# Cross-attention, two layers: the last unit column by column

## The chip, the cores and the metric

The kernel runs on one core of a Trainium2 chip. The metric is the device time of one execution in microseconds (us); the median of three runs is given. A core has a matrix engine (TensorE, PE in the rows), three elementwise engines (VectorE is DVE, ScalarE is ACT, GpSimd is POOL), and SyncE (SP), which issues the transfers here. Each engine works through its own list of instructions in order and waits at semaphores for the others.

## The reference, cut to what matters

Two layers of the same block follow each other; the output of the first is the input `emb` of the second. There are 32 batches, 224 rows of `emb` of width 512, and 750 rows of `latent` of width 256.

```python
q = emb @ Wq + bq;  k = latent @ Wk + bk;  v = latent @ Wv + bv
w = softmax((q @ k.T) / sqrt(512), axis=1)     # over the 224 rows of emb
x = w @ v + emb
out = (x - mean(x)) * rsqrt(var(x) + 1e-6) * gamma + beta
```

The softmax runs over the rows of `emb`, so it is taken for each of the 750 rows of `latent` by itself.

## The kernel before

A **unit** is one layer of one batch: unit u has layer u % 2, and `Unit(LAST)` is unit 65 (layer 1 of batch 31). Unit 64 does not exist, so the unit in front of the last on the engines is unit 63 (layer 1 of batch 30). A turn of the loop works on two units at once and on parts of the units before and after them; `turn` in each engine's block lists what the engine does, and that list is the order of the engine. The first and last turns are written out, the ones between run in a loop.

The 750 rows of `latent` are six **columns** of 125 (`MC`, `MP`), the 224 rows of `emb` two **halves** of 112 (`TH`, `TP`). For one unit:

- TensorE makes the scores of two columns at a time into one of two banks (`score_product`, L562 to L567). VectorE adds a row to each column of 125x224, takes the maximum over the 224, and puts the shifted scores into `probs` (`score_max`, L970).
- ScalarE takes the exponential and its sum, three columns in a row (`exps`, L745). VectorE inverts three sums (`invert_sum`, L978), and ScalarE multiplies three columns by them (`normalise`, L754).
- TensorE multiplies `probs` with the raw context: `o_product` (L586) takes one half l of the 256 context features with all six columns, then the other. An fp32 product is two passes of the engine, so there are 24 passes in all. GpSimd adds the six columns (`sum_thirds`, `sum_two`, `sum_probs`, L1155 to L1173), and two more small products of that sum make `r` (L592), which stands behind o in the same bank.
- ScalarE and VectorE split o into a high and a low part (`o_hi` L765, `o_lo` L984), and TensorE multiplies both with Wv (`pv_product`, L612 to L617, two halves of six passes).
- VectorE: `residual` (L1002, x + r times bv), `add_pv` (L1012), `half_moments` (L1018), `moments` (L1026), `add_eps` (L1032). GpSimd: `inverse_deviation` (L1179, both halves at once). VectorE: `shift` (L1039). ScalarE: `standardise` (L778). GpSimd: `scale` (times gamma, L1198) and `add_beta` (L1209). SyncE stores the unit.
- For the last unit alone VectorE does gamma and beta instead of GpSimd (`finish`, L1048 and L1050), and each half is stored by itself (`store`).

In the order before, unit 63's `shift` stands between unit 65's maxima on VectorE, its `standardise` between unit 65's two groups of exponentials on ScalarE, and its `scale` and `add_beta` ahead of unit 65's sums on GpSimd.

Of the kernel before, what the change touches and what calls it, by code (L numbers as in the profile page):

```python
# [87 lines left out]
def build_xattn(nc, x, ctx, weights, out):  # L88
# [16 lines left out]
    with ExitStack() as stack:  # L105
# [145 lines left out]
        ln_done = sem("ln_done")  # L251
        last_zg_done = sem("last_zg_done")
# [41 lines left out]

# [123 lines left out]
        def _(pe):  # L419
# [150 lines left out]
            def o_product(u, l):  # L570
                if not u.real:
                    return
# [23 lines left out]
            def pv_product(u, h):  # L596
                if not u.real:
                    return
# [19 lines left out]
                ins.then_inc(pv_ready, 1)  # L618

# [35 lines left out]
            turns(pe, turn)  # L655

        @block.scalar
        def _(act):
# [80 lines left out]
            def exps(u, half):  # L740
                if not u.real:
                    return
# [5 lines left out]

            def normalise(u, half):
                if not u.real:  # L750
                    return
# [6 lines left out]
            def o_hi(u, l):  # L758
                if not u.real:
                    return  # L760
# [6 lines left out]
            def standardise(u, h):  # L767
                if not u.real:
                    return
# [55 lines left out]
            turns(act, turn)  # L825

        @block.vector
        def _(dve):
# [127 lines left out]
            def score_max(u, c):  # L957
                if not u.real:
                    return
# [12 lines left out]

            def invert_sum(u, half):
                if not u.real:
                    return
# [4 lines left out]
            def o_lo(u, l):  # L980
                if not u.real:
# [5 lines left out]
            def residual(u, h):  # L987

                if not u.real:
                    return  # L990
                if h == 0:

                    dve.wait_ge(oT_hi_done, u.n(m=2, add=R_HALF - 1))
# [8 lines left out]
                dve.scalar_tensor_tensor(out=y[0:TP, u.par, h, :], in0=bv_row[0:TP, u.layer, :], scalar=r_psum[:, h:h + 1],  # L1002
# [3 lines left out]
            def add_pv(u, h):  # L1006

                if not u.real:
# [5 lines left out]
            def half_moments(u, h):  # L1014
                if not u.real:
# [4 lines left out]
            def moments(u, h):  # L1020

                if not u.real:
# [4 lines left out]

            def add_eps(u):
                if not u.real:
# [4 lines left out]
            def shift(u, h):  # L1034

                if not u.real:
# [5 lines left out]
            def finish(u, h):  # L1042

                dve.wait_ge(z_done, u.n(m=2, add=h - 1))

                dve.wait_ge(stored[u.slot], u.turns(16, -16))
                o = y_out[0:TP, u.slot, h, :]
                dve.tensor_tensor(o, z[0:TP, u.layer, h, :], gamma_row[0:TP, u.layer, :], ALU.mult).then_inc(last_zg_done, 1)  # L1048
                dve.wait_ge(last_zg_done, h + 1)
# [207 lines left out]
```

## Time and profile before

| what | value |
|---|---|
| median of 3 runs | 1048.97 us (1046.97 to 1050.87) |
| the profiled execution | 1046.14 us |
| its span, first to last instruction | 1044.2 us |
| busy: TensorE, VectorE, ScalarE, GpSimd | 96%, 84%, 64%, 54% of the span |

The rows below come from the profile of that one execution. A timeline row gives the start, the time that the instruction (or a run of like ones, x the count) took, the engine, the line, and what it writes and reads; in brackets stands how long the engine was idle before it and who ended that. All starts are us from the beginning of the span.

### The profile page before, as it was taken

To read this page: it belongs to the slowest core of one execution; us is meant where nothing else is said; L and a number is where in the kernel's file an instruction comes from. 1 tells how busy PE (TensorE), PEld (TensorE's weight loads), DVE (VectorE), ACT (ScalarE), POOL (GpSimd) and SP (SyncE) were. 2 spreads that over 40 slices of the span, in tenths; PEclk is the share of its full clock that TensorE was granted. 3 is DMA by queue.
4 is the path that set the end of the run, shared out by engine and by line. 5 is a ranking of instruction groups with operands and counts; after the bars stand their busy time and mean duration, and the time that the engine had idled before them with its cause. 6 is when DMAs were issued, how large, how long until landed. Compare 5 with 4: busy or idle time off the path is not lost.

```text
span 1044.2 us, 23852 instructions
## 1 busy us (share of the span) xinstructions
PE 999.7 (96%) x6928; PEld 936.8 (90%) x6928; DVE 873.3 (84%) x2607; ACT 667.8 (64%) x1873; POOL 564.0 (54%) x517
## 2 busy tenths in 40 slices
PE   6688999999999999999999999999999999999984
PEld 4577999999999999999999999999999999999973
DVE  3676888888988988898988888898898888888864
ACT  1335667766676677666666766767667667676643
POOL 0031556566555565665556556555565565555653
PEclk8998999999999999999999999999999999999997
DMA  8853444444454444444544443445444434453101
GB/s 170 178 127 58 88 103 96 99 93 85 98 111 94 103 99 99 88 87 99 112 94 102 96 101 82 93 101 112 94 97 101 98 78 99 105 113 78 48 18 36
DMA packets 384828, 100.07 MB, mean 96 GB/s; under 512 B 318352, under 2 KB 368400, under 8 KB 384784
## 3 DMA queue, kind: packets, MB, share of 16 engines
q1 hardware_dynamic: 381952, 98.21, 44.0%
q10 hardware_dynamic: 2832, 1.32, 0.7%
q8 instruction: 22, 0.36, 0.1%
q14 instruction: 22, 0.18, 0.1%
HBM read 84.81 MB, written 14.68 MB: 95 GB/s over the span
## 4 chain that ended last, share of the span: by engine, by line
PE 87%; DVE 3%; issue 2%; SPq 2%; ACT 2%; POOL 2%; DMA 1%; ACTq 0%; POOLq 0%; DVEq 0%
PE oq_bank L586 26%; PE score_bank L562 8%; PE score_bank L563 7%; PE score_bank L567 7%; PE pv_bank L617 5%; PE oq_bank L538 5%; PE pv_bank L612 5%; PE pv_bank L613 5%; PE oq_bank L533 5%; PE oq_bank L534 5%; PE t_bank L498 2%; PE oq_bank L592 2%; PE t_bank L515 1%; SPq L353 1%; PE pv_bank L454 1%
## 5 line engine op out<-in xcount | busy, mean ns | idle before, releaser
L586 PE MATMUL oq_bank<-probs,raw 125*128 125x224 f32 x1536 | 316.4, 356 | 4.2 <-ACT probs L754 4.2
L586 PEld LDWEIGHTS oq_bank<-probs,raw 125*128 125x128 f32 x1536 | 284.2, 192 | 6.0 <-issue 3.3
L745 ACT ACTIVATE probs<-probs,neg_max 125x224 f32<-125x224 f32 x384 | 180.6, 472 | 145.7 <-DVE neg_max L970 145.7
L1155 POOL TENSOR_TENSOR psum<-probs 125x672 f32<-125x672 f32 x64 | 103.2, 1612 | 297.0 <-ACT probs L754 296.9
L562 PE MATMUL score_bank<-qT_hi,cT_hi 128*125 128x224 f32 x768 | 199.7, 286 | 4.1 <-ACT cT_hi L702 3.1
L563 PE MATMUL score_bank<-qT_hi,cT_lo 128*125 128x224 f32 x768 | 189.2, 273 | 0.0
L754 ACT ACTIVATE probs<-probs,rsum 125x224 f32<-125x224 f32 x384 | 153.2, 472 | 10.3 <-DVE rsum L978 9.1
L1198 POOL TENSOR_TENSOR y_out<-z,gamma_row 112x512 f32<-112x512 f32 x62 | 93.2, 1524 | 118.2 <-ACT z L778 118.2
L562 PEld LDWEIGHTS score_bank<-qT_hi,cT_hi 128*125 128x125 f32 x768 | 145.5, 189 | 8.9 <-issue 3.5
L567 PE MATMUL score_bank<-qT_lo,cT_hi 128*125 128x224 f32 x768 | 146.9, 273 | 0.0
L563 PEld LDWEIGHTS score_bank<-qT_hi,cT_lo 128*125 128x125 f32 x768 | 145.7, 190 | 0.0
L970 DVE CUSTOM_DVE_ANT_0 probs<-score_bank,d_row 125x224 f32<-125x224 f32 x384 | 139.0, 380 | 4.8 <-PE score_bank L567 2.9
L533 PE MATMUL oq_bank<-xT_hi,A_hi 128*128 128x224 f32 x512 | 122.1, 277 | 0.6 <-ACT xT_hi L717 0.5
L1002 DVE SCALAR_TENSOR_TENSOR y<-bv_row,oq_bank,x 112x512 f32<-112x512 f32 x128 | 106.7, 855 | 19.1 <-ACT oT_hi L765 19.1
L534 PE MATMUL oq_bank<-xT_hi,A_lo 128*128 128x224 f32 x512 | 122.0, 276 | 0.0
L567 PEld LDWEIGHTS score_bank<-qT_lo,cT_hi 128*125 128x125 f32 x768 | 115.0, 189 | 0.1
L778 ACT ACTIVATE z<-y,nmr,rstd 112x512 f32<-112x512 f32 x128 | 97.0, 806 | 15.6 <-DVE nmr L1039 15.6
L612 PE MATMUL pv_bank<-Wv_hi,oT_hi 128*112 128x512 f32 x256 | 105.4, 412 | 0.0
L922 DVE TENSOR_TENSOR xT_lo<-t_bank,xT_hi 128x448 fp32r<-128x448 f32 x128 | 78.8, 616 | 30.8 <-ACT xT_hi L717 30.8
L533 PEld LDWEIGHTS oq_bank<-xT_hi,A_hi 128*128 128x128 f32 x512 | 98.9, 193 | 6.3 <-ACT xT_hi L717 0.6
L534 PEld LDWEIGHTS oq_bank<-xT_hi,A_lo 128*128 128x128 f32 x512 | 99.0, 193 | 3.9
L613 PE MATMUL pv_bank<-Wv_lo,oT_hi 128*112 128x512 f32 x256 | 100.9, 394 | 0.0
(97 smaller groups left out, 2009.1 us busy)
## 6 DMA issues: line engine op xcount, KB each, us to landing
raw<-in_ctx_dram SPq DMA_DIRECT2D x64, 375.0 KB
cb<-in_ctx_dram SPq DMA_DIRECT2D x256, 92.0 KB
xb<-in_x_dram SPq DMA_DIRECT2D x128, 112.0 KB, 3.0
x<-in_x_dram SPq DMA_DIRECT2D x32, 448.0 KB, 3.6
out_dram<-y_out SPq DMA_DIRECT2D x31, 448.0 KB, 6.6
cb<-in_ctx_dram SPq DMA_DIRECT2D x128, 3.5 KB
y<-in_L_xattn_Wq_dram SPq DMA_DIRECT2D x2, 512.0 KB, 5.2
Wq_next<-in_L_xattn_Wq_dram SPq DMA_DIRECT2D x2, 512.0 KB, 5.3
```

What stands on the lines that cost most here:

```text
L533: nc.tensor.matmul(o, A_hi[:, u.layer, e, l * P:(l + 1) * P], xT_hi[:, u.par, e, :], start=(e == 0), stop=False)
L534: nc.tensor.matmul(o, A_lo[:, u.layer, e, l * P:(l + 1) * P], xT_hi[:, u.par, e, :], start=False, stop=False)
L562: nc.tensor.matmul(o, cT_hi[:, u.slot, l, cols], qT_hi[:, l, :], start=(l == 0), stop=False)
L563: nc.tensor.matmul(o, cT_lo[:, u.slot, l, cols], qT_hi[:, l, :], start=False, stop=False)
L567: ins = nc.tensor.matmul(o, cT_hi[:, u.slot, l, cols], qT_lo[:, l, :], start=False, stop=(l == LC - 1))
L586: ins = nc.tensor.matmul(o, raw[0:MP, u.slot, c, cols], probs[0:MP, u.par4, c, :], start=(c == 0), stop=(c == MC - 1))
L612: nc.tensor.matmul(o, oT_hi[:, l, rows], Wv_hi[:, u.layer, l, :], start=(l == 0), stop=False)
L613: nc.tensor.matmul(o, oT_hi[:, l, rows], Wv_lo[:, u.layer, l, :], start=False, stop=False)
L745: ins = act.activation(probs[0:MP, u.par4, c, :], probs[0:MP, u.par4, c, :], ACT.Exp, bias=neg_max[0:MP, u.par4, c:c + 1], scale=-1.0, acc ...
L754: ins = act.activation(probs[0:MP, u.par4, c, :], probs[0:MP, u.par4, c, :], ACT.Identity, scale=rsum[0:MP, u.par4, c:c + 1])
L970: dve.tensor_tensor_reduce(probs[0:MP, u.par4, c, :], b[0:MP, (c % 2) * T:(c % 2 + 1) * T], d_row[0:MP, :], -SCALE, 3.4e38, ALU.add, ALU.m ...
L1002: dve.scalar_tensor_tensor(out=y[0:TP, u.par, h, :], in0=bv_row[0:TP, u.layer, :], scalar=r_psum[:, h:h + 1], in1=(x0, x1)[u.layer][0:TP, ...
```

## The change

For the last unit alone, everything from the maxima on is taken out of the turns and written behind them, in an order of its own.

- VectorE takes a maximum, ScalarE the exponential of that one column as soon as it is there (`last_exp`), VectorE its reciprocal and the scaling (`last_normalise`, instead of ScalarE's `normalise`).
- TensorE takes both halves of o for each column as it comes (`last_o_product`); r goes to another bank (`last_r` in `t_bank`).
- GpSimd adds column after column (`last_sum_probs`).
- The residual of half 1 stands behind the moments of half 0. Each half has its own `last_add_eps` and `last_inverse_deviation`, and its LayerNorm is two passes of VectorE: (y - mean) times gamma (`last_centre`), then times 1/deviation plus beta (`last_scale`). ScalarE and the `shift` have no part in it.
- Unit 63's `shift` goes behind unit 65's column 1 on VectorE, its `standardise` behind all six exponentials on ScalarE, its `scale` and `add_beta` behind the sums on GpSimd.

```diff
+            def last_o_product(u):
+                pe.wait_ge(resid_done, u.n(-1, 2))
+                for c in range(MC):
+                    pe.wait_ge(last_probs_done, c + 1)
+                    for l in range(LC):
+                        ins = nc.tensor.matmul(oq_bank[l][:, 0:T], raw[0:MP, u.slot, c, l * P:(l + 1) * P], probs[0:MP, u.par4, c, :],
+                                               start=(c == 0), stop=(c == MC - 1))
...
+            def last_exp(u, c):
+                act.wait_ge(smax_done, u.n(m=6, add=c + 1 - 6))
+                act.activation(probs[0:MP, u.par4, c, :], probs[0:MP, u.par4, c, :], ACT.Exp,
...
+            def last_normalise(u, c):
+                dve.wait_ge(last_exp_done, c + 1)
+                dve.reciprocal(rsum[0:MP, u.par4, c:c + 1], ssum[0:MP, u.par4, c:c + 1]).then_inc(last_rsum_done, 1)
+                dve.wait_ge(last_rsum_done, c + 1)
+                dve.tensor_scalar(probs[0:MP, u.par4, c, :], probs[0:MP, u.par4, c, :], rsum[0:MP, u.par4, c:c + 1], None,
+                                  ALU.mult).then_inc(last_probs_done, 1)
...
-                o = y_out[0:TP, u.slot, h, :]
-                dve.tensor_tensor(o, z[0:TP, u.layer, h, :], gamma_row[0:TP, u.layer, :], ALU.mult).then_inc(last_zg_done, 1)
-                dve.wait_ge(last_zg_done, h + 1)
-                dve.tensor_tensor(o, o, beta_row[0:TP, u.layer, :], ALU.add).then_inc(last_ln_done, 1)
+            def last_centre(u, h):
...
+                dve.scalar_tensor_tensor(out=y_out[0:TP, u.slot, h, :], in0=y[0:TP, u.par, h, :], scalar=mv[0:TP, u.par, h, 0:1],
+                                         in1=gamma_row[0:TP, u.layer, :], op0=ALU.subtract, op1=ALU.mult).then_inc(last_zg_done, 1)
+            def last_scale(u, h):
+                dve.wait_ge(rstd_done, u.n(add=h))
+                dve.wait_ge(last_zg_done, h + 1)
+                o = y_out[0:TP, u.slot, h, :]
+                dve.scalar_tensor_tensor(out=o, in0=o, scalar=rstd[0:TP, u.par, h:h + 1],
+                                         in1=beta_row[0:TP, u.layer, :], op0=ALU.mult, op1=ALU.add).then_inc(last_ln_done, 1)
...
+            def last_sum_probs(u):
+                for c in range(1, MC):
+                    pool.wait_ge(last_probs_done, c + 1)
...
+                    pool.tensor_tensor(to, of, probs[0:MP, u.par4, c, :], ALU.add).then_inc(done, 1)
+            def last_inverse_deviation(u, h):
+                pool.wait_ge(ve_done, u.n(add=h))
+                pool.tensor_tensor(rstd[0:TP, u.par, h:h + 1], ve[0:TP, u.par, h:h + 1], minus_half[0:TP, h:h + 1],
+                                   ALU.pow).then_inc(rstd_done, 1)
```

The list of VectorE behind the turns (TensorE, ScalarE and GpSimd call their parts in the order of the points above):

```diff
+            score_max(u, 0, True)
+            score_max(u, 1, True)
+            score_max(u, 2, True)
+            last_normalise(u, 0)
+            score_max(u, 3, True)
+            last_normalise(u, 1)
+            shift(unit_in_front, 0, True)
+            shift(unit_in_front, 1, True)
+            last_normalise(u, 2)
+            score_max(u, 4, True)
+            last_normalise(u, 3)
+            score_max(u, 5, True)
+            last_normalise(u, 4)
+            last_normalise(u, 5)
...
+            residual(u, 0, True)
+            add_pv(u, 0, True)
+            half_moments(u, 0, True)
+            residual(u, 1, True)
+            moments(u, 0, True)
+            last_add_eps(u, 0)
+            last_centre(u, 0)
+            add_pv(u, 1, True)
+            half_moments(u, 1, True)
+            last_scale(u, 0)
+            moments(u, 1, True)
+            last_add_eps(u, 1)
+            last_centre(u, 1)
+            last_scale(u, 1)
```

On VectorE, from the third column of the last unit to its last reciprocal, the order before (nmr is unit 63's `shift`, L978 the inverted sums of three columns):

```order
L970 ISA probs,neg_max<-score_bank,d_row 125x224
L970 ISA neg_max 125x1
L1039 TENSOR_SCALAR nmr<-mv,rstd 112x1
L970 ISA probs,neg_max<-score_bank,d_row 125x224
L970 ISA neg_max 125x1
L978 RECIPROCAL rsum<-ssum 125x3
```

and the same place now (L1020 is `score_max`, L1026 and L1028 are `last_normalise`):

```order
L1020 ISA probs,neg_max<-score_bank,d_row 125x224
L1020 ISA neg_max 125x1
L1026 RECIPROCAL rsum<-ssum 125x1
L1028 TENSOR_SCALAR probs<-probs,rsum 125x224
L1020 ISA probs,neg_max<-score_bank,d_row 125x224
L1020 ISA neg_max 125x1
L1026 RECIPROCAL rsum<-ssum 125x1
L1028 TENSOR_SCALAR probs<-probs,rsum 125x224
L1105 TENSOR_SCALAR nmr<-mv,rstd 112x1 x2
```

Each column now has its reciprocal and its scaling on VectorE, and unit 63's two nmr stand behind the second of them.

GpSimd's last operations before, from unit 63's 1/deviation on (y_out is unit 63's output, psum the sum of unit 65's columns):

```order
L1179 TENSOR_TENSOR rstd<-ve,minus_half 112x2
L1198 TENSOR_TENSOR y_out<-z,gamma_row 112x512 x2
L1209 TENSOR_TENSOR y_out<-y_out,beta_row 112x512 x2
L1155 TENSOR_TENSOR psum<-probs 125x672
L1163 TENSOR_TENSOR psum<-psum 125x224
L1173 TENSOR_TENSOR psum_all<-psum 125x224
L1179 TENSOR_TENSOR rstd<-ve,minus_half 112x2
```

and now:

```order
L1302 TENSOR_TENSOR rstd<-ve,minus_half 112x2
L1290 TENSOR_TENSOR psum<-probs 125x224
L1290 TENSOR_TENSOR psum<-psum,probs 125x224 x3
L1290 TENSOR_TENSOR psum_all<-psum,probs 125x224
L1319 TENSOR_TENSOR y_out<-z,gamma_row 112x512 x2
L1328 TENSOR_TENSOR y_out<-y_out,beta_row 112x512 x2
L1295 TENSOR_TENSOR rstd<-ve,minus_half 112x1 x2
```

Unit 63's four passes have moved from ahead of the sums to behind them, and unit 65's two 1/deviations stand behind those passes.

The end of VectorE's list before, from the residuals of the last unit:

```order
L1002 SCALAR_TENSOR_TENSOR y<-bv_row,oq_bank,x 112x512 x2
L1012 TENSOR_TENSOR y<-pv_bank,y 112x512
L1018 BN_STATS bn<-y 112x6
L1012 TENSOR_TENSOR y<-pv_bank,y 112x512
L1026 BN_AGGR mv<-bn 112x2
L1018 BN_STATS bn<-y 112x6
L1026 BN_AGGR mv<-bn 112x2
L1032 TENSOR_SCALAR ve<-mv 112x2
L1039 TENSOR_SCALAR nmr<-mv,rstd 112x1 x2
L1048 TENSOR_TENSOR y_out<-z,gamma_row 112x512
L1050 TENSOR_TENSOR y_out<-y_out,beta_row 112x512
```

and now, up to the second half's statistics and the first half's last pass (behind it the second half goes the same way):

```order
L1063 SCALAR_TENSOR_TENSOR y<-bv_row,t_bank,x 112x512
L1073 TENSOR_TENSOR y<-pv_bank,y 112x512
L1079 BN_STATS bn<-y 112x6
L1063 SCALAR_TENSOR_TENSOR y<-bv_row,t_bank,x 112x512
L1087 BN_AGGR mv<-bn 112x2
L1092 TENSOR_SCALAR ve<-mv 112x1
L1113 SCALAR_TENSOR_TENSOR y_out<-y,mv,gamma_row 112x512
L1073 TENSOR_TENSOR y<-pv_bank,y 112x512
L1079 BN_STATS bn<-y 112x6
L1121 SCALAR_TENSOR_TENSOR y_out<-y_out,rstd,beta_row 112x512
```

The first half's LayerNorm now stands among the second half's sums, and every pass of it reads two operands of 112x512.

## Rows read from the trace of the kernel before

**Rows 1.** The page: its head, and L586's weight loads (busy us, mean ns | idle).
```profile
span 1044.2 us, 23852 instructions
...
L586 PEld LDWEIGHTS oq_bank<-probs,raw 125*128 125x128 f32 x1536 | 284.2, 192 | 6.0 <-issue 3.3
```

**Rows 2.** Timeline, VectorE: the first and the third maximum of unit 65.
```profile
1018.04 0.39 DVE L970 CUSTOM_DVE_ANT_0 probs<-score_bank,d_row 125x224 f32<-125x224 f32 x1
...
1018.89 0.39 DVE L970 CUSTOM_DVE_ANT_0 probs<-score_bank,d_row 125x224 f32<-125x224 f32 x1
```

**Rows 3.** Timeline, ScalarE: first exponential, unit 63's standardise, both groups of normalise.
```profile
1019.32 0.48 ACT L745 ACTIVATE probs<-probs,neg_max 125x224 f32<-125x224 f32 x1 [3.52 <-DVE neg_max L970]
...
1020.73 1.51 ACT L778 ACTIVATE z<-y,nmr,rstd 112x512 f32<-112x512 f32 x2
1022.14 1.21 ACT L754 ACTIVATE probs<-probs,rsum 125x224 f32<-125x224 f32 x3
...
1024.99 1.23 ACT L754 ACTIVATE probs<-probs,rsum 125x224 f32<-125x224 f32 x3 [0.24 <-DVE rsum L978]
```

**Rows 4.** Timeline, TensorE: the last scores, the o product in two runs, r.
```profile
1019.99 0.38 PE L567 MATMUL score_bank<-qT_lo,cT_hi 128*125 128x224 f32 x2
...
1023.50 2.58 PE L586 MATMUL oq_bank<-probs,raw 125*128 125x224 f32 x6 [3.13 <-ACT probs L754]
...
1026.27 4.93 PE L586 MATMUL oq_bank<-probs,raw 125*128 125x224 f32 x18 [0.20 <-ACT probs L754]
...
1031.04 0.46 PE L592 MATMUL oq_bank<-ones,psum_all 125*112 125x1 f32 x4
```

**Rows 5.** Windows: length, busy of five engines, granted clock, DMA share, GB/s.
```profile
1021.00:1022.00 1.00, 0.00 (x0) 0.00 (x0) 0.73 (x5) 1.00 (x2) 0.39 (x1) 1.00 0.00 0
1022.00:1023.00 1.00, 0.00 (x0) 0.00 (x0) 0.00 (x0) 1.00 (x4) 1.00 (x2) 0.52 0.00 0
...
1026.00:1028.00 2.00, 1.80 (x6) 1.57 (x6) 0.00 (x0) 0.22 (x1) 2.00 (x2) 0.50 0.28 81
...
1029.00:1031.00 2.00, 2.00 (x12) 2.00 (x11) 0.39 (x1) 0.27 (x1) 0.58 (x1) 1.00 0.05 17
```

**Rows 6.** Timeline from the residuals on: VectorE, GpSimd's 1/deviation, VectorE's last pass.
```profile
1032.24 1.41 DVE L1002 SCALAR_TENSOR_TENSOR y<-bv_row,oq_bank,x 112x512 f32<-112x512 f32 x2
...
1036.92 0.70 POOL L1179 TENSOR_TENSOR rstd<-ve,minus_half 112x2 f32<-112x2 f32 x1 [7.34 <-DVE ve L1032]
...
1040.80 0.69 DVE L1050 TENSOR_TENSOR y_out<-y_out,beta_row 112x512 f32<-112x512 f32 x1
```

**Rows 7.** Timeline, GpSimd: two of unit 63's passes, one addition of 125x224.
```profile
1021.61 2.49 POOL L1198 TENSOR_TENSOR y_out<-z,gamma_row 112x512 f32<-112x512 f32 x2 [2.93 <-ACT z L778]
...
1028.92 0.66 POOL L1173 TENSOR_TENSOR psum_all<-psum 125x224 f32<-125x224 f32 x1
```

**Rows 8.** Single lines over the whole trace: durations in ns, minimum/median/maximum.
```profile
L1002 DVE SCALAR_TENSOR_TENSOR y<-bv_row,oq_bank,x x128: 745/752/1835, 65.3 to 1032.9; 112x512 f32<-112x512 f32 x128
...
L1032 DVE TENSOR_SCALAR ve<-mv x64: 156/247/902, 72.2 to 1036.7; 112x2 f32<-112x2 f32 x64
...
L1198 POOL TENSOR_TENSOR y_out<-z,gamma_row x62: 1262/1312/1839, 127.5 to 1022.8; 112x512 f32<-112x512 f32 x62
```

**Rows 9.** Timeline, GpSimd and VectorE together: two places where they meet.
```profile
1000.68 1.61 POOL L1155 TENSOR_TENSOR psum<-probs 125x672 f32<-125x672 f32 x1
1001.41 0.90 DVE L1032 TENSOR_SCALAR ve<-mv 112x2 f32<-112x2 f32 x1
...
1007.42 1.29 POOL L1198 TENSOR_TENSOR x<-z,gamma_row 112x512 f32<-112x512 f32 x1
1007.59 1.67 DVE L1002 SCALAR_TENSOR_TENSOR y<-bv_row,oq_bank,x 112x512 f32<-112x512 f32 x1
1008.79 1.61 POOL L1209 TENSOR_TENSOR x<-x,beta_row 112x512 f32<-112x512 f32 x1
```

**Rows 10.** The chain that ended last: start, length of one PV pass.
```profile
1012.35 0.23 PE pv_bank L612
```

More of the change, by code:

```diff
@@ L293, in x_in, with is_last, is_in_front @@
             return z[0:TP, 0, h, :] if u.layer else x0[0:TP, u.slot, h, :]
+        last_unit, unit_in_front = Unit(LAST), Unit(LAST - 2)
+        def is_last(u):
+            return u.j is None and u.u == LAST
+        def is_in_front(u):
+            return u.j is None and u.u == LAST - 2
+        last_r = t_bank[1][0:TP, 0:TH]
         fold_bank = [score_bank + pv_bank, pv_bank]
@@ L756, in normalise, with o_hi @@
                 ins.then_inc(probs_done, 1)
-            def o_hi(u, l):
-                if not u.real:
+            def o_hi(u, l, at_end=False):
+                if not u.real or is_last(u) != at_end:
                     return
@@ L825, in _ @@
             turns(act, turn)
+            for c in range(MC):
+                last_exp(last_unit, c)
+            standardise(unit_in_front, 0, True)
+            standardise(unit_in_front, 1, True)
+            o_hi(last_unit, 0, True)
+            o_hi(last_unit, 1, True)
         @block.vector
@@ L985, in o_lo, with residual @@
                                   ALU.subtract).then_inc(oT_lo_done, 1)
[L987 to L989 removed]
+            def residual(u, h, at_end=False):
+                if not u.real or is_last(u) != at_end:
                     return
                 if h == 0:
[L993 removed]
+                    if at_end:
+                        dve.wait_ge(last_r_ready, 1)
+                    else:
+                        dve.wait_ge(oT_hi_done, u.n(m=2, add=R_HALF - 1))
                     if u.first:
@@ L1180, in inverse_deviation, with scale @@
                                    ALU.pow).then_inc(rstd_done, 1)
-            def scale(u, h):
-                if not u.real:
-                    return
-                if u.j is None and u.u == LAST:
+            def scale(u, h, at_end=False):
+                if not u.real or is_last(u) or is_in_front(u) != at_end:
                     return
@@ L1229, in _ @@
             turns(pool, turn)
+            last_sum_probs(last_unit)
+            for h in range(TH):
+                scale(unit_in_front, h, True)
+            for h in range(TH):
+                add_beta(unit_in_front, h, True)
+            for h in range(TH):
+                last_inverse_deviation(last_unit, h)
 _NAMES = ("Wq", "bq", "Wk", "bk", "Wv", "bv", "gamma", "beta")
```

96 lines of the change are left out of this document (61 added, 35 removed).

## The prediction

> **What bounds the kernel now.** The change touches only the last unit (unit 65, batch 31, layer 1) and the second half of the unit before it (unit 63), so I read the end of the trace and leave the first 1018 us as they are. Times below are the trace's, less 1000 us; the last instruction of VectorE ends at 41.49 [rows 6], 2.7 us before the span ends [rows 1] (the last store), and the end moves as that instruction moves.
>
> I first read the timeline from 18 us on, engine by engine, asking at each step which wait ended last. VectorE begins the six score maxima at 18.04; two small operations of unit 63 stand between them [rows 2]. ScalarE may start the first three exponentials only when three maxima are there, at 19.32; in its queue unit 63's two standardise passes (1.51 us) come next, then three normalise passes, and the last three of those begin at 24.99 and take 1.23, so all probabilities are ready at 26.22 [rows 3]. TensorE has ended the scores at 20.37 and waits 3.13 us for the first half of the probabilities [rows 4]. Then I read the windows: in that pause the granted clock falls from full to half (1.2 of 2.4 GHz) between 22 and 23 and is back only in the stretch from 29 on [rows 5]. So the 24 passes of the o product (two per product) run late and mostly at half clock; with r they end at 31.50 [rows 4]. The rest is a chain of single steps, mostly on VectorE: residuals from 32.24, sums, moments, 1/deviation on GpSimd at 36.92 for both halves at once, ScalarE's two passes, VectorE's gamma and beta, end 41.49 [rows 6].
>
> **The change, part by part.**
>
> *Maxima, exponentials, normalise.* The first exponential needs one maximum, so ScalarE starts at about 18.47 instead of 19.32 and is paced by VectorE. ScalarE loses six normalise passes. Unit 63's standardise stands behind all six exponentials. VectorE gains six reciprocals of one element and six scalings of 125x224. Three maxima end at about 19.15 (pitch 0.31 to 0.40 from [rows 2]). A reciprocal is priced as the smallest tensor_scalar, 0.16 to 0.17 [rows 8]. No row shows a scaling of 125x224 in SBUF. Bounds: 0.16 (the same operation on two elements, L1032's minimum) and 0.39 (a maximum over 125x224 [rows 2]). I take 0.28, between them.
>
> One row raises this price. L1032, the two-element tensor_scalar, took 0.90 us at 1.41, ending at 2.31, just after GpSimd's sum of 1.61 from 0.68 ended at 2.29; a two-input pass begun at 7.59 under GpSimd's pass of 7.42 to 8.71 took 1.67 and ended 0.55 after it; and the next GpSimd pass, behind that, took 1.61 instead of 1.29 [rows 9]. I read this as: such a VectorE operation and a GpSimd operation go one after the other, in the order in which they begin. The change puts a GpSimd addition of 0.66 [rows 7] behind every scaled column but the first. So after column 1 the pitch is 0.07 (signal) + 0.66 + about 0.22 (the rest of the scaling) = 0.95, not the 0.85 of VectorE's own work. Column 1 is ready at 19.15 + 0.49 (reciprocal, gap, scaling) + 0.25 to 0.31 (the fourth maximum) + 0.49 = 20.4; column 5, the last, at 20.4 + 4 x 0.95 = 24.2, against 26.22. Behind a scaling that waits stand the next maximum and the next column; TensorE's last scores don't wait for them, since the two maxima that free their bank come first. With 0.39 a scaling it is 24.8.
>
> *The o product.* It needs one column at a time for both halves. Column 0 is there before the scores end, so TensorE goes on without a pause at 20.37. At full clock a pass over 224 columns takes 0.19 (the mean of L586's weight loads, which pace it, is 0.192 [rows 1]). 24 x 0.19 = 4.56, so 24.93 by itself; column 5's four passes give 24.2 + 0.76 = 24.96. Both ends agree: o at 24.95. The sum for r is ready at 24.2 + 0.07 + 0.66 = 24.93, and r takes about 0.4 [rows 4]: 25.35, against 31.50. This 6.15 us is the main gain: some 2 us from the earlier probabilities, 1 to 2 from doing both halves while columns come, the rest from a clock that does not fall.
>
> *o_hi, o_lo, PV.* Unit 63's standardise (1.51) follows the last exponential (starts 22.6, frees ScalarE at 23.1) and lasts to 24.6, just in time. o_hi 24.6 to 25.33, o_lo to 25.76. PV of half 0: six passes at 0.23 [rows 10] from 25.35, ready 26.75.
>
> *What takes its place: GpSimd's queue.* Before, unit 63's four gamma and beta passes ran from 21.61 [rows 7] while VectorE was idle. Now they stand behind the five additions: first pass from 24.95, 1.25 each, right over VectorE's LayerNorm of unit 65. VectorE's two-input operations there (residual, the new centre and scale passes; 0.75 each alone, by the median of L1002 [rows 8]; a free one adds 0.67 behind another) must take turns:
> - residual 0 is wanted at 25.76, goes at 26.2, ends 26.75. Half 0: sum to 27.47, statistics to 28.2 (0.69 each, as L1050 [rows 6]).
> - residual 1 is wanted at 28.1, but the third pass (28.0 to 29.25) holds: ends 29.8.
> - moments and eps 0 (two of 0.17): 30.2. Centre 0 waits for the fourth pass (29.8 to 31.05): 31.6.
> - sum 1 to 32.3, statistics 1 to 33.0, scale 0 to 33.65 (its 1/deviation came at about 32.2), moments and eps 1 to 34.0.
> - 1/deviation of half 1: 0.70 on GpSimd [rows 6] plus 0.1 of signals, beside centre 1 (0.67); if its read queues behind centre 1 it costs up to 0.5 more: 34.8 to 35.3. Scale 1: 0.75. End 35.6 to 36.0, taken 35.8.
>
> Removed from the end: nmr, ScalarE's two passes and two of VectorE's passes for the second half; added: centre and scale. Stores need nothing new: unit 63's store starts at 31.1 and is done before the last one starts. SyncE's queue keeps its order.
>
> **Sum.** 41.49 - 35.8 = 5.7 us. The profiled execution took 1046.14 (span 1044.2 and 1.9 around it), so 1040.4 in its terms. The median of the three runs is 1048.97, 2.8 above it; I take the gain from the median: **1043.3 us**, 0.54% less.
>
> **Rivals.**
> - *No turns taken* (GpSimd and VectorE don't hold each other up, 7.59's row being something else): residual 0 ends 26.5, residual 1 28.8, end 34.1, gain 7.4: 1041.6. Against it: three rows that end with GpSimd's operation. For it: a median L1002 of 0.75. 12%.
> - *GpSimd keeps its turn over two passes of a row* (the second doesn't wait for the first): residual 0 ends 27.95, the end moves to 36.6, gain 4.9: 1044.1. No row shows VectorE wanting in there. 9%.
> - *The columns don't flow* (the change doesn't do what it says): scalings and additions block each other beyond 0.95 a column, TensorE pauses, and the clock falls as in [rows 5]. With half clock from 22 on, two columns are through at 21.9 and four more take 1.5 each: o at 27.95, then r and PV at half clock, end 38.7, gain 2.8: 1046.2. 14%.
> - *Half-rate passes.* The scale and centre passes are scalar_tensor_tensor with two fp32 inputs in SBUF. If the four new ones took twice the 0.69 of the passes they replace, the end would be 2.1 to 2.8 later (all four are on VectorE's way to it, centre 1 partly beside 1/deviation): gain about 3.3, 1045.7. The row speaks against: L1002, the same operation, shape and kind of inputs, has a minimum of 0.745 [rows 8], L1050's 0.69 [rows 6] and hardly more. 2%. The Trainium skill states the rule (Vector Engine (DVE) Microarchitecture Reference, Points that are easy to get wrong: such an operation with two non-bf16 SBUF sources "halves throughput"); this trace's 0.745 against 0.69 does not agree.
> - *Slower: GpSimd's queue is the end.* 1/deviation of both halves now stands behind five additions and unit 63's four passes. From 1/deviation of half 0 to the end are about 3.1 us (scale 0, moments, eps, 1/deviation, scale 1), so the kernel gets slower than before if that is ready after 38.4, and by over 0.5% after 43.6: the four passes would have to take over 3.1 us each from 24.95. The longest such pass in the trace took 1.84 [rows 8], and VectorE wants at most three turns meanwhile. 3%, most of it within 0.5%.
>
> The forecast has 60%: gain 5.0 to 6.2, depending on the scaling's width (0.6 between the bounds) and on the read of the second 1/deviation (0.5).
>
> **How the numbers follow.** About 0.5% (5.2 us) is what a measurement of this kernel can tell from no change, and the forecast lies close to that. Of its 60% I give 43 to a gain over 5.2 us; with the 12 of the first rival that is 0.55. Of the slower rival 1 to 2 count as slower: 0.02. The rest, 0.43, is a small gain. The forecast, the two neighbours and the clock rival span gains of 2.8 to 7.4, 1041.6 to 1046.2; the three runs lie 2 us to each side of their median, which widens the lower end more than the upper: **1040.3 to 1046.2**.
>
> **What would show it.** In the profile after: no 3 us pause of TensorE between scores and o, and a granted clock of 1.00 from 20 to 27; the last scaled column near 24.2; r near 25.4; residual and centre rows longer than 1 us that end 0.5 after a GpSimd pass; the last VectorE pass near 35.8; the trace before 1018 us unchanged. Wrong would be: a column pitch over 1.2 us, a clock at half before 25, or residuals of 0.75 under GpSimd's passes.

## The result and the profile after

The changed kernel took **1041.98 us** (median of 7 runs, 1037.72 to 1044.76); the kernel before, beside it, 1049.2 us (median of 7, 1046.97 to 1051.36). The ratio is 0.993, with a 95% interval of 0.9913 to 0.9947: 7.2 us less, between 5.6 and 9.1. The forecast was 1043.3 us, a gain of 5.7.

The two profiled executions differ by more than the medians: 1046.14 us before, 1037.72 after, 8.4 us. The page's head and the weight loads of the o product, which answer to [rows 1] (L603 is the o product of all other units; it holds 24 x 63 loads now):

```profile
span 1035.8 us, 23857 instructions
...
L603 PEld LDWEIGHTS oq_bank<-probs,raw 125*128 125x128 f32 x1512 | 278.0, 191 | 1.6 <-ACT probs L798 1.2
```

VectorE's timeline: the first maximum, the scalings of columns 0, 2 and 5, and the LayerNorm's steps, where before [rows 2] and [rows 6] stand:

```profile
1015.98 0.39 DVE L1020 CUSTOM_DVE_ANT_0 probs<-score_bank,d_row 125x224 f32<-125x224 f32 x1
...
1017.22 0.34 DVE L1028 TENSOR_SCALAR probs<-probs,rsum 125x224 f32<-125x224 f32 x1
...
1018.66 0.52 DVE L1028 TENSOR_SCALAR probs<-probs,rsum 125x224 f32<-125x224 f32 x1
...
1021.20 0.60 DVE L1028 TENSOR_SCALAR probs<-probs,rsum 125x224 f32<-125x224 f32 x1
...
1023.61 0.75 DVE L1063 SCALAR_TENSOR_TENSOR y<-bv_row,t_bank,x 112x512 f32<-112x512 f32 x1
...
1026.02 1.27 DVE L1063 SCALAR_TENSOR_TENSOR y<-bv_row,t_bank,x 112x512 f32<-112x512 f32 x1
...
1027.49 1.47 DVE L1113 SCALAR_TENSOR_TENSOR y_out<-y,mv,gamma_row 112x512 f32<-112x512 f32 x1
...
1031.14 0.74 DVE L1113 SCALAR_TENSOR_TENSOR y_out<-y,mv,gamma_row 112x512 f32<-112x512 f32 x1
1032.34 0.75 DVE L1121 SCALAR_TENSOR_TENSOR y_out<-y_out,rstd,beta_row 112x512 f32<-112x512 f32 x1 [0.45 <-POOL rstd L1295]
```

TensorE's timeline, o and r, against [rows 4]: 24 passes in one piece, no pause in front.

```profile
1018.15 4.72 PE L643 MATMUL oq_bank<-probs,raw 125*128 125x224 f32 x24
...
1022.71 0.46 PE L650 MATMUL t_bank<-ones,psum_all 125*112 125x1 f32 x4
```

The windows over these passes (columns as in [rows 5], the granted clock is the third value from the end): full clock throughout, where before it stood at 0.50 until about 1028.9.

```profile
1018.00:1020.00 2.00, 2.00 (x13) 2.00 (x13) 1.93 (x10) 0.95 (x4) 1.31 (x2) 1.00 0.00 0
1020.00:1022.00 2.00, 2.00 (x13) 1.91 (x12) 1.65 (x7) 1.70 (x6) 1.44 (x3) 1.00 0.04 8
1022.00:1024.00 2.00, 2.00 (x13) 1.74 (x13) 1.08 (x3) 1.09 (x3) 2.00 (x3) 1.00 0.00 0
```

GpSimd's timeline: the last addition, unit 63's four passes one by one, and the two 1/deviations.

```profile
1021.88 0.66 POOL L1290 TENSOR_TENSOR psum_all<-psum,probs 125x224 f32<-125x224 f32 x1 [0.21 <-DVE probs L1028]
1022.49 1.28 POOL L1319 TENSOR_TENSOR y_out<-z,gamma_row 112x512 f32<-112x512 f32 x1
...
1023.72 1.79 POOL L1319 TENSOR_TENSOR y_out<-z,gamma_row 112x512 f32<-112x512 f32 x1
1025.48 1.26 POOL L1328 TENSOR_TENSOR y_out<-y_out,beta_row 112x512 f32<-112x512 f32 x1
...
1026.71 1.71 POOL L1328 TENSOR_TENSOR y_out<-y_out,beta_row 112x512 f32<-112x512 f32 x1
...
1028.38 1.00 POOL L1295 TENSOR_TENSOR rstd<-ve,minus_half 112x1 f32<-112x1 f32 x1
1031.30 1.00 POOL L1295 TENSOR_TENSOR rstd<-ve,minus_half 112x1 f32<-112x1 f32 x1 [1.92 <-DVE ve L1092]
```

The chain that ended last, as the profile follows it back, runs through that queue of GpSimd up to half 0's 1/deviation, and then through 1.89 us for which it names no wait:

```profile
1021.88 0.66 POOL psum_all L1290
1022.54 2.97 POOL y_out L1319 x2
1025.51 2.90 POOL y_out L1328 x2
1028.42 0.96 POOL rstd L1295
1029.38 1.89 issue
```

Before, the same view ran through GpSimd's queue too, with 7.30 us of that kind behind it:

```profile
1028.92 0.66 POOL psum_all L1173
1029.58 7.30 issue
```

So the view alone does not tell what sets the end. What GpSimd's queue costs is shown by e3 below.

To compare traces that start the end at different moments, I use two stretches. The **tail** runs from the start of unit 65's first maximum to the end of VectorE's last pass. The **approach** runs from unit 65's first transposes on TensorE to that maximum; the change does not touch its instructions. The last column is the granted clock in the window from 30 to 60 us.

| kernel | transposes begin | approach | first maximum | last pass ends | tail | clock 30-60 us |
|---|---|---|---|---|---|---|
| before | 1005.53 | 12.51 | 1018.04 | 1041.49 | 23.45 | 0.94 |
| after | 1005.09 | 10.89 | 1015.98 | 1033.09 | 17.11 | 0.94 |
| e1 columns alone | 1005.93 | 12.50 | 1018.43 | 1036.34 | 17.91 | 0.89 |
| e2 LayerNorm alone | 1006.89 | 12.50 | 1019.39 | 1041.63 | 22.24 | 0.84 |
| e3 unit 63's passes 2 wide | 1004.64 | 12.52 | 1017.16 | 1033.01 | 15.85 | 0.94 |
| e4 additions 2 wide | 1006.85 | 10.89 | 1017.74 | 1034.29 | 16.55 | 0.77 |
| e5 before, pause filled | 1005.19 | 12.47 | 1017.66 | 1039.86 | 22.20 | 0.94 |
| e6 o behind all columns | 1008.59 | 12.30 | 1020.89 | 1042.27 | 21.38 | 0.89 |
| e7 o half by half | 1008.13 | 12.48 | 1020.61 | 1038.66 | 18.05 | 0.77 |
| e8 sums in PSUM | 1007.21 | 12.49 | 1019.70 | 1035.43 | 15.73 | 0.89 |
| e9 e8, pauses filled | 1007.24 | 10.89 | 1018.13 | 1033.86 | 15.73 | 0.89 |
| e10 after, pauses filled | 1009.61 | 10.90 | 1020.51 | 1037.62 | 17.11 | 0.83 |

The profiled pair's 8.4 us are 0.44 at the transposes (5.53 - 5.09), 1.62 in the approach and **6.34 in the tail**. Only the tail is the change's. It can be told to about 0.01 us: two pairs of kernels in the table have the same instructions in the tail (after and e10, e8 and e9), and each pair has the same tail.

### The profile page after: what moved, and what is told of

Its sections match the earlier page's. It is cut to its first block and busy times, and to the rows that moved or that the text cites. A ratio compares the mean times of both kernels' runs of the same rounds, so it can differ in the third digit from the quotient of the medians.

```text
span 1035.8 us, 23857 instructions
## 1 busy us (share of the span) xinstructions
PE 995.0 (96%) x6928; PEld 933.6 (90%) x6928; DVE 876.7 (85%) x2616; ACT 664.2 (64%) x1865; POOL 566.5 (55%) x520
## 5 line engine op out<-in xcount | busy, mean ns | idle before, releaser
L603 PE MATMUL oq_bank<-probs,raw 125*128 125x224 f32 x1512 | 308.8, 354 | 0.8 <-ACT probs L798 0.8
L603 PEld LDWEIGHTS oq_bank<-probs,raw 125*128 125x128 f32 x1512 | 278.0, 191 | 1.6 <-ACT probs L798 1.2
L782 ACT ACTIVATE probs<-probs,neg_max 125x224 f32<-125x224 f32 x378 | 177.8, 472 | 141.3 <-DVE neg_max L1020 141.2
L798 ACT ACTIVATE probs<-probs,rsum 125x224 f32<-125x224 f32 x378 | 150.7, 472 | 9.9 <-DVE rsum L1036 8.5
L1020 DVE CUSTOM_DVE_ANT_0 probs<-score_bank,d_row 125x224 f32<-125x224 f32 x384 | 138.8, 379 | 4.7 <-PE score_bank L584 2.9
```

Source lines behind the costliest of these rows:

```text
L603: ins = nc.tensor.matmul(o, raw[0:MP, u.slot, c, cols], probs[0:MP, u.par4, c, :], start=(c == 0), stop=(c == MC - 1))
L782: ins = act.activation(probs[0:MP, u.par4, c, :], probs[0:MP, u.par4, c, :], ACT.Exp, bias=neg_max[0:MP, u.par4, c:c + 1], scale=-1.0, acc ...
L798: ins = act.activation(probs[0:MP, u.par4, c, :], probs[0:MP, u.par4, c, :], ACT.Identity, scale=rsum[0:MP, u.par4, c:c + 1])
L1020: dve.tensor_tensor_reduce(probs[0:MP, u.par4, c, :], b[0:MP, (c % 2) * T:(c % 2 + 1) * T], d_row[0:MP, :], -SCALE, 3.4e38, ALU.add, ALU.m ...
```

## The experiments

My theory was that of the prediction: the columns carry the gain, by earlier probabilities, by o taken in the order in which columns come, and by a clock that stays up; VectorE's passes and GpSimd's take turns, and this gives some of it back. The rivals: the LayerNorm carries it; the clock alone does; there are no turns. Each diff is against the changed kernel unless it says otherwise.

**e1 and e2: one half of the change each.** e1 keeps the columns and has the LayerNorm of before (two ScalarE passes, one 1/deviation for both halves, gamma and beta on VectorE); e2 the other way round.

```diff
+            residual(u, 1, True)
...
-            last_centre(u, 0)
...
-            last_scale(u, 0)
...
+            shift(u, 0, True)
+            shift(u, 1, True)
+            finish(u, 0)
+            finish(u, 1)
```

> The changed kernel with its column part (single columns, scaling on VectorE, o column by column, unit 63's work behind), but the last unit's LayerNorm as it was before the change (both residuals first, one 1/deviation for both halves, standardise on ScalarE, gamma and beta as two VectorE passes). The measure is the stretch from the start of unit 65's first maximum to the end of VectorE's last pass: 23.45 us before, 17.11 after. Theory (the column part brings nearly all of the gain, because the new LayerNorm's saving is eaten by taking turns with GpSimd): 17.4 to 18.0. Rival (the two-pass LayerNorm is worth what its removed steps took, over 1.2 us): 18.3 or more.

Measured: tail 17.91 us. VectorE's and GpSimd's rows of e1:

```profile
1026.06 2.44 DVE L1065 SCALAR_TENSOR_TENSOR y<-bv_row,t_bank,x 112x512 f32<-112x512 f32 x2
...
1024.94 3.01 POOL L1330 TENSOR_TENSOR y_out<-z,gamma_row 112x512 f32<-112x512 f32 x2
```

```diff
-            for c in range(MC):
-                last_exp(last_unit, c)
...
-            last_o_product(last_unit)
...
-            last_sum_probs(last_unit)
```

> The other part alone: three columns at a time, normalise on ScalarE, one half of o after the other and unit 63's work where it was before the change; only the last unit's LayerNorm is the new one (residual of half 1 behind the statistics of half 0, two VectorE passes a half, one 1/deviation a half). GpSimd has then done unit 63's passes before the LayerNorm begins. From the first maximum to the end of VectorE's last pass: theory (without GpSimd beside it the new LayerNorm saves about 1.2 us) 22.0 to 22.5, every residual, centre and scale pass at 0.75; rival (the new LayerNorm saves nothing by itself) 23.3 or more.

Measured: tail 22.24 us; VectorE's last three passes of e2:

```profile
1038.76 0.73 DVE L1109 SCALAR_TENSOR_TENSOR y_out<-y_out,rstd,beta_row 112x512 f32<-112x512 f32 x1
1039.69 0.74 DVE L1101 SCALAR_TENSOR_TENSOR y_out<-y,mv,gamma_row 112x512 f32<-112x512 f32 x1
1040.88 0.75 DVE L1109 SCALAR_TENSOR_TENSOR y_out<-y_out,rstd,beta_row 112x512 f32<-112x512 f32 x1 [0.45 <-POOL rstd L1267]
```

So the columns alone take 5.54 us out of the tail (23.45 - 17.91), the LayerNorm alone 1.21; together 6.34, which is 0.41 less than the sum. The columns carry the gain. In e1 the two residuals took 2.44 us for the 1.41 of [rows 6]: GpSimd's moved passes are felt there too.

**e3: unit 63's passes taken away.** The four gamma and beta passes that the change moved write 2 columns instead of 512 (all of unit 63's output but two features of each row is left out).

```diff
-                pool.tensor_tensor(o, o, beta_row[0:TP, u.layer, :], ALU.add).then_inc(ln_done, 1)
+                w = 2 if at_end else E
+                pool.tensor_tensor(o[:, 0:w], o[:, 0:w], beta_row[0:TP, u.layer, 0:w], ALU.add).then_inc(ln_done, 1)
```

> The changed kernel with unit 63's four gamma and beta passes on GpSimd two elements wide instead of 512 (unit 63's output is left out but for two features of each half). Waits and order stay. Theory (VectorE's two-input passes and GpSimd's passes take turns): residual 1 and centre 0 at 0.75 instead of 1.27 and 1.47, and the stretch from first maximum to last pass 1.2 to 1.4 us shorter than the 17.11 of the changed kernel: 15.7 to 15.9. Rival (these two waited for something else): 17.0 to 17.2.

Measured: tail 15.85. Residual 1 and centre 0 of e3:

```profile
1027.21 0.74 DVE L1063 SCALAR_TENSOR_TENSOR y<-bv_row,t_bank,x 112x512 f32<-112x512 f32 x1
1028.15 0.74 DVE L1113 SCALAR_TENSOR_TENSOR y_out<-y,mv,gamma_row 112x512 f32<-112x512 f32 x1
```

With GpSimd out of the way, residual 1 takes 0.74 for 1.27 and centre 0 takes 0.74 for 1.47. These two differences, 0.53 + 0.73 = 1.26, are the whole difference of the tails (17.11 - 15.85 = 1.26). The turns are shown, and their price in this kernel is 1.26 us.

**e4: the additions taken away.** GpSimd's five additions write 2 columns instead of 224 (the sum for r is left out).

```diff
-                    pool.tensor_tensor(to, of, probs[0:MP, u.par4, c, :], ALU.add).then_inc(done, 1)
+                    pool.tensor_tensor(to[:, 0:2], of[:, 0:2], probs[0:MP, u.par4, c, 0:2], ALU.add).then_inc(done, 1)
```

> The changed kernel with GpSimd's five additions of the last unit's columns two elements wide instead of 224 (the sum for r is left out but for two rows). Theory: the scalings of columns 2 to 5 go from 0.45 to 0.60 down to 0.34 like those of columns 0 and 1, the last column is ready about 0.4 us earlier, but o ends no earlier, because TensorE works its 24 passes of 0.19 without a gap from the end of the scores (o's end 6.7 to 6.8 us behind the first maximum, as with the additions); the stretch to VectorE's last pass changes only by how its passes now meet GpSimd's, 16.7 to 17.5. Rival (the columns set o's end): o ends 0.3 us or more earlier.

Measured: tail 16.55. The last scaling, residual 1 and o of e4:

```profile
1022.66 0.34 DVE L1028 TENSOR_SCALAR probs<-probs,rsum 125x224 f32<-125x224 f32 x1
...
1027.79 1.44 DVE L1063 SCALAR_TENSOR_TENSOR y<-bv_row,t_bank,x 112x512 f32<-112x512 f32 x1
...
1019.92 4.71 PE L643 MATMUL oq_bank<-probs,raw 125*128 125x224 f32 x24
```

All six scalings take 0.34, so the 0.45 to 0.60 of after are turns with the additions. The last column is ready 5.26 us after the first maximum instead of 5.82. Yet r starts at 6.72 for 6.73: TensorE's 24 passes, not the columns, set the end of o. The tail still fell, below the expected stretch: GpSimd's passes came earlier and met others of VectorE's (residual 1 held 0.70, centre 0 not at all; 1.26 - 0.70 = 0.56, which is 17.11 - 16.55; residual 0 took 0.93, but the sum behind it waited for PV anyway). Where two queues meet decides the price, not how many passes there are.

**e5: the clock alone.** The kernel before, with 26 constant products on TensorE, read by nobody, in the pause ahead of o.

```diff
+                if u.j is None and u.u == LAST and l == 0:
+                    for _ in range(26):
+                        nc.tensor.matmul(t_bank[1][:, 0:T], A_hi[:, 1, 0, 0:P], Wv_hi[:, 1, 0, 0:T], start=True, stop=True)
```

> The kernel before, with 26 products of constants (224 columns, into a bank that nobody reads) on TensorE between the last unit's scores and its o product, so that it doesn't pause there; nothing else is changed. From the first maximum to the end of VectorE's last pass 23.45 us before. Theory (part of the gain is the clock): the granted clock stays at full in the whole o product, its 24 passes take 0.19 each, and the end comes about 1.4 us earlier, 21.8 to 22.3; most of o's lateness is the order, not the clock. Rival (the clock is the whole of it): 19 or less. Rival (the clock does not matter): 23.3 or more.

Measured: tail 22.20. TensorE's rows of e5, and two windows, against [rows 4] and [rows 5]:

```profile
1019.84 3.06 PE L585 MATMUL t_bank<-Wv_hi,A_hi 128*128 128x224 f32 x26
1023.04 1.40 PE L589 MATMUL oq_bank<-probs,raw 125*128 125x224 f32 x6
1025.90 3.67 PE L589 MATMUL oq_bank<-probs,raw 125*128 125x224 f32 x18 [1.46 <-ACT probs L757]
```

```profile
1022.00:1023.00 1.00, 0.90 (x9) 0.72 (x7) 0.00 (x0) 1.00 (x4) 1.00 (x2) 1.00 0.00 0
...
1026.00:1027.00 1.00, 1.00 (x6) 1.00 (x7) 0.00 (x0) 0.00 (x0) 1.00 (x2) 1.00 0.00 0
```

With TensorE kept at work the clock stays at 1.00 and the 18 passes take 3.67 for 4.93. The tail is 1.25 shorter: the clock alone, without any reordering, is worth about a fifth of the 6.34.

**e6 and e7: the order of o.** e6 waits for all six columns before the first pass of o; e7 takes one half after the other, each as its columns come.

```diff
                 for c in range(MC):
-                    pe.wait_ge(last_probs_done, c + 1)
+                    pe.wait_ge(last_probs_done, MC)
```

> The changed kernel with the o product waiting for all six columns instead of taking each as it comes. TensorE then pauses some 3.7 us behind the scores. Theory (columns as they come are the core of the gain, and they keep the clock): the granted clock falls in the pause, o ends 6 us later than in the changed kernel, the stretch from first maximum to last pass 22 to 23 us instead of 17.11. Rival (the clock stays): 20.3 to 20.8. Rival (o's start does not set the end): 17.1 to 17.5.

Measured: tail 21.38, below the expected stretch. TensorE's o and two windows of e6:

```profile
1026.85 6.46 PE L643 MATMUL oq_bank<-probs,raw 125*128 125x224 f32 x24 [3.62 <-DVE probs L1028]
```

```profile
1026.00:1027.00 1.00, 0.15 (x1) 0.18 (x2) 0.67 (x2) 1.00 (x2) 0.79 (x2) 1.00 0.00 0
...
1028.00:1029.00 1.00, 1.00 (x4) 0.89 (x4) 0.00 (x0) 0.00 (x0) 1.00 (x2) 0.50 0.00 0
```

TensorE pauses 3.62 us, and the clock falls to half as in [rows 5], but behind the pause, when o is already running. The 24 passes take 6.46 for 4.72. o ends 12.42 us after the first maximum (1026.85 + 6.46 - 1020.89) for 6.89 in after, 5.53 later; the tail grew by 4.27 only. I had not counted what comes back: by then GpSimd had ended unit 63's passes, so residual 1 and centre 0 took 0.74 each, and 5.53 - 1.26 = 4.27.

```diff
-                for c in range(MC):
-                    pe.wait_ge(last_probs_done, c + 1)
-                    for l in range(LC):
+                for l in range(LC):
+                    for c in range(MC):
+                        pe.wait_ge(last_probs_done, c + 1)
```

> The changed kernel with one half of o after the other (all six columns for half 0 as they come, then all six for half 1) instead of both halves for each column. Theory: half 1's 12 passes follow the last column, o ends about 1.8 us later (8.5 behind the first maximum instead of 6.7), the stretch to VectorE's last pass 18.3 to 19.0 instead of 17.11; if the half-used TensorE loses its clock, near 20.5. Rival (the order of the halves does not matter): 17.0 to 17.3.

Measured: tail 18.05, again a little below. The end of o in e7, in its last piece, and the clock over it:

```profile
1026.48 2.92 PE L643 MATMUL oq_bank<-probs,raw 125*128 125x224 f32 x14 [0.23 <-DVE probs L1028]
```

```profile
1027.00:1028.00 1.00, 1.00 (x7) 1.00 (x6) 0.39 (x1) 0.37 (x2) 1.00 (x2) 1.00 0.00 0
```

Half by half, TensorE waits at each column for want of other work, and ends o 8.79 us after the first maximum, 1.90 later than after. The short pauses did not cost the clock here. Of the 1.90 the tail kept 0.94; residual 0 was held and residual 1 and centre 0 were not.

**e8: what the turns suggest.** VectorE's sums, which read one operand from SBUF and one from PSUM, were not held by the GpSimd passes beside them (L1073 took 0.69 and 0.68 in after). So the last unit's sums and centred rows stay in PV's PSUM bank, half 1 gets its input rows first and the r term after, and both 1/deviations are asked for before the first scale.

```diff
+            def last_residual(u, h):
+                dve.wait_ge(last_sum_done, 2)
+                o = pv_bank[h][0:TP, :]
+                dve.scalar_tensor_tensor(out=o, in0=bv_row[0:TP, u.layer, :], scalar=last_r[:, h:h + 1], in1=o,
+                                         op0=ALU.mult, op1=ALU.add).then_inc(resid_done, 1)
...
+                dve.scalar_tensor_tensor(out=o, in0=o, scalar=mv[0:TP, u.par, h, 0:1],
+                                         in1=gamma_row[0:TP, u.layer, :], op0=ALU.subtract, op1=ALU.mult).then_inc(last_zg_done, 1)
```

> A version of the changed kernel for the last unit alone: the sum of PV and residual, the statistics and the centred rows stay in PV's bank instead of SBUF, so that every VectorE pass of the LayerNorm but residual 0 reads one operand from that bank and one from SBUF; for half 1 the input rows are added first and r times bv after; both halves' 1/deviation are asked for before the first scale pass. Theory (VectorE takes turns with GpSimd only where it reads two operands from SBUF): no pass of 1 us or more, no wait for the second 1/deviation, the stretch from first maximum to last pass 15.3 to 15.8 instead of 17.11, the run 7 to 9 us below the kernel before. Rival (operands in that bank cost more, or turns are taken all the same): 17 or more.

Measured: tail 15.73; a median of **1039.2 us** (6 runs, 1035.68 to 1039.97) against 1048.24, ratio 0.9907 (0.9886 to 0.9929). That is 9.0 us less, at the upper end of what I expected; the interval overlaps with that of the changed kernel, so only the tail tells the two apart. GpSimd's and VectorE's rows of e8:

```profile
1029.20 2.49 POOL L1348 TENSOR_TENSOR y_out<-y_out,beta_row 112x512 f32<-112x512 f32 x2
1031.65 0.56 POOL L1315 TENSOR_TENSOR rstd<-ve,minus_half 112x1 f32<-112x1 f32 x1
```

```profile
1030.70 0.75 DVE L1121 SCALAR_TENSOR_TENSOR pv_bank<-bv_row,t_bank,pv_bank 112x512 f32<-112x512 f32 x1
1031.36 0.75 DVE L1135 SCALAR_TENSOR_TENSOR pv_bank<-pv_bank,mv,gamma_row 112x512 f32<-112x512 f32 x1
```

Residual 1 (30.70) ran in the middle of GpSimd's passes (29.20 to 31.69), in 0.75, and those took 2.49 for the two, which is their time alone [rows 7]. Here neither holds the other, with one of VectorE's two operands in PSUM. The tail is 0.12 below that of e3, where GpSimd's four passes were all but taken away. 1/deviation took 0.56 instead of 1.00, and the last wait of 0.45 is gone. The 1.38 us that e8 saves (17.11 - 15.73) belong to the operands in PSUM and the new order together; I did not run them apart. Nor is a second operand of full width in SBUF needed for a hold: the scalings read one of 125x224 and a column of one element, and the additions held them (e4).

**e9 and e10: the approach.** In eight of the ten traces so far the approach took 12.3 to 12.5 us, in two 10.89. In all of those eight (my expectation below says seven) the granted clock stood at 0.50 behind the transposes for 3 to 3.5 us; in the two it stayed at 1.00. Both kernels got sixteen constant products on TensorE around unit 65's transposes, e9 on top of e8, e10 on top of the changed kernel.

```diff
+                if is_last(u):
+                    for _ in range((5, 11)[g]):
+                        nc.tensor.matmul(t_bank[1][:, 0:T], A_hi[:, 1, 0, 0:P], Wv_hi[:, 1, 0, 0:T], start=True, stop=True)
```

> The kernel with the sums in PSUM, and on TensorE five constant products of 224 columns (0.118 us each, 26 took 3.06 us in an earlier run) ahead of the last unit's first transposes and eleven ahead of the second, where TensorE had paused 0.62 and 1.30 us; their result is read by nobody. In seven of the ten traces so far the clock fell to 0.50 in the microseconds behind these pauses, and the products there took up to 0.75 us instead of 0.39. If the pauses bring the clock down, it stays at 1.00 from 1003 us to the last unit's first maximum, the tail stays 15.7 us, the runs that had lost up to 2 us lose none and the median of 1039.2 comes to 1037.0 to 1038.3 us with a smaller scatter. Rival: the clock falls for another reason, whatever TensorE does there; then it is again 0.5 to 0.7 around 1008 to 1012 us and the median stays 1039 to 1040 us.

> The changed kernel with the same sixteen constant products on TensorE around the last unit's transposes. The tail from the last unit's first maximum to the last pass stays 17.1 us. If the pauses bring the clock down: 1.00 in all of 1003 to 1013 us, and a median of 1038.5 to 1040.5 us, where the changed kernel had 1037.7 to 1044.8 and a median of 1042.0 us. Rival: the clock falls there anyway, 1041 to 1043 us.

Measured: the window over the stretch behind the transposes, in e8,

```profile
1009.00:1012.00 3.00, 2.89 (x10) 2.28 (x11) 3.00 (x5) 0.54 (x1) 2.92 (x3) 0.55 0.00 0
```

and in e9:

```profile
1009.00:1012.00 3.00, 2.94 (x21) 2.54 (x21) 3.00 (x5) 0.55 (x1) 2.92 (x3) 1.00 0.00 0
```

The clock held in both kernels, the approach took 10.89 and 10.90, and the tails were what they had been, 15.73 and 17.11. That part of the theory is supported, by two traces of two filled against two of ten unfilled; as the pauses alone left the clock up twice, they are not the whole cause. The medians do not follow so well. e9: 1037.88 us (6 runs, 1036.72 to 1041.77), ratio 0.9911 (0.9892 to 0.9929), within the expectation but not to be told from e8, and its scatter of 5.05 us is not smaller than e8's 4.29, as I had expected it to be. e10: 1042.05 (1038.6 to 1042.33), ratio 0.9935 (0.992 to 0.9951), no better than the changed kernel, where I had expected 1038.5 to 1040.5. The row that says why its profiled run was late is ahead of everything changed: its transposes began at 1009.61, 4.52 us later than in after. The table's last column goes with this. The four traces with a clock of 0.94 between 30 and 60 us have the transposes at 1004.64 to 1005.53, the eight with 0.77 to 0.89 at 1005.93 to 1009.61. Within the eight the two do not go together (0.77 at 1006.85, 0.89 at 1008.59). I did not test what lowers the clock there; that it is the cause of the scatter is argued, not shown.

## Why the prediction was right, point by point

The predicted time lay 1.3 us above the median, and the mechanism forecast is the one that the traces show. The tail's gain of 6.34 us lies a little above the 5.0 to 6.2 that I gave the forecast. By its own steps, in us after the first maximum (18.04 before, 15.98 after):

| step | forecast | measured |
|---|---|---|
| last column ready | 6.16 | 5.82 |
| o through | 6.91 | 6.89 |
| residual 0 begins | 8.16 | 7.63 |
| residual 1 ends | 11.76 | 11.31 |
| centre 0 ends | 13.56 | 12.98 |
| second 1/deviation ends | 16.76 to 17.26 | 16.32 |
| VectorE's last pass ends | 17.76 | 17.11 |

- *Columns and o.* Right in kind and nearly in size. A scaling alone took 0.34 us (e4), between the bounds and above the 0.28 taken. The additions followed each other every 0.87 us, not 0.95: 0.21 between two of them, where I had put 0.29. The Trainium skill (VectorE: DVE Perf Modes, The perf-mode tier table) gave 0.28 us for the scaling by my estimate from it (0.16 + 0.117, written as 0.27 there); the row's 0.34 decides.
- *Residual 0 was not held.* Here a term was mis-sized. I had GpSimd's first pass from 6.91 to 8.16, so that residual 0 would wait 0.44. With the shorter pitch it began at 6.51 (1022.49) and ended at 7.79, just as residual 0 came in at 7.63; now GpSimd's second pass waited, 1.79 for 1.28. This reached the end through GpSimd's queue, not through VectorE's own: the sum behind residual 0 waited 0.33 for PV and began at 8.70, as forecast (8.71). But residual 0 ended at 8.38 for 8.71, so GpSimd's third pass ended at 10.76 for 11.21, and residual 1, which that pass held, ended 0.45 earlier. That is most of the 0.65 by which the tail came out shorter. My sign of being wrong, a residual of 0.75 under GpSimd's passes, is met by residual 0 to the letter; turns were taken all the same, with GpSimd waiting.
- *The two holds further on* came as forecast. Residual 1 ended 0.55 after a GpSimd pass (1025.48 + 1.26 = 1026.74, and 1027.29), centre 0 0.54 after the next (1028.42, and 1028.96). e3 priced them at 1.26 us. The Trainium skill (SBUF — State Buffer, Who interferes with whom) says that a VectorE instruction with two SBUF inputs "contends with a GpSimd instruction that reads SBUF", and that the order of issue decides who waits. Residual 0 (GpSimd's next pass 1.79 for 1.28), e3 (1.26 us), and e8 (0.75 with one operand in PSUM) agree.
- *1/deviation.* I had 0.70 plus a possible 0.5. It took 1.00, both times beside a centre pass of VectorE (the second ended at 1032.30, 0.42 after the centre at 1031.14 + 0.74), and 0.56 in e8, where that pass reads PSUM. The bound held, and the value taken was close.
- *What the gain is made of.* I had put "some 2 us" on earlier probabilities, "1 to 2" on both halves at once and the rest, some 2 to 3, on the clock. The probabilities were ready 2.36 us earlier (8.18 us after the first maximum before, 5.82 now). Taking o half by half costs 1.90 at o's end (e7). The clock alone was 1.25 us (e5), and 1.74 in e6 (6.46 - 4.72). The clock was over-priced.
- *Before 1018 us* I had expected the traces to agree. They do not: 2.06 us of the profiled pair's difference lie there. The medians' gain of 7.2 is 0.9 more than the tail's 6.34, well inside the interval of 5.6 to 9.1.

The rivals: no turns falls by e3. That GpSimd keeps its turn over two passes falls by residual 0, which came in between two passes of one row. Columns that do not flow fall by one piece of o at full clock. Half-rate passes fall by 0.73 to 0.75 wherever nothing held them. GpSimd's queue did hold up the end, but its second 1/deviation was ready 16.32 us after the first maximum; to make the kernel slower, half 0's alone would have had to come after 20.4 (38.4 - 18.04).

This row is the approach in the trace of before, with the clock at 0.72,

```profile
1007.50:1013.50 6.00, 6.00 (x28) 5.14 (x29) 5.35 (x9) 0.99 (x2) 2.82 (x2) 0.72 0.00 0
```

and this the same window of after, with 41 products in the same time instead of 28:

```profile
1007.50:1013.50 6.00, 5.99 (x41) 5.12 (x40) 5.91 (x10) 1.44 (x4) 2.38 (x2) 1.00 0.00 0
```

## What to carry to other kernels

At the end of a program, where one unit runs alone, feed the consumer by the smallest piece that the producer can finish, and let it work on all its outputs per piece: 5.54 of 6.34 us came from that, the clock that it keeps up included. When work of another engine is moved over such an end, list which passes read two operands from SBUF on VectorE while GpSimd reads there, and count scalings of one wide operand too (0.45 to 0.60 for 0.34 here); keeping one operand in PSUM, with the second 1/deviation asked for earlier, took 1.38 us more out of the tail. Compare a change on a stretch that starts at a fixed instruction, because whole runs of the same code can differ by as much as the change is worth: the seven runs of the changed kernel span 7.0 us.

## What the runs showed of the hardware

- The approach has two lengths for the same instructions, 10.89 us and about 12.5. In the shorter one the granted clock stays at 1.00 (2.4 GHz) behind TensorE's pauses of 0.62 and 1.29 us around the transposes; in the longer it stands at the half (1.2 GHz) for 3 to 3.5 us. Constant products in the pauses gave the shorter one in both kernels that had them.
- The fall can come after the pause. In e6 TensorE had been idle for 3.62 us at full clock, and the clock fell within the first microsecond of its next work (1026.85 on): it was 1.00 up to 1027.0, 0.70 in the half microsecond behind, and 0.50 from 1027.5.
- Two accumulations that alternate between two PSUM banks, with weights of their own each, run at the pace of one: 24 passes in 4.72 us, 0.20 each, where 18 in a row took 3.67 (e5), also 0.20.
- VectorE's reciprocal and tensor_scalar on one element a partition were not held: they took 0.15 to 0.17 us beside GpSimd's passes in the trace of after. The scalings of 125x224 there were (0.45 to 0.60 for 0.34), and the two-element one of [rows 9] had been.
